# Transposes of an expert tile issued in two groups instead of five

## What was changed

TensorE now issues `turn_h(t, 1)` right behind `turn_h(t, 0)`, and `turn_h(t, 2)`, `turn_h(t, 3)` and `turn_x(t + 1)` together between the first and the second down step. ScalarE and VectorE take their copies in the matching order, and the splits of weight units 6 and 7 move behind the parts of x.

```diff
--- before.py
+++ after.py
@@ -466,14 +466,14 @@
                 gate_up(t, 1, e)
                 gate_up(t, 2, e)
                 turn_h(t, 0)
+                turn_h(t, 1)
                 gate_up(t, 3, e)
-                turn_h(t, 1)
                 down(t, 0, e)
                 turn_h(t, 2)
+                turn_h(t, 3)
+                turn_x(t + 1)
                 down(t, 1, e)
-                turn_h(t, 3)
                 down(t, 2, e)
-                turn_x(t + 1)
                 down(t, 3, e)
 
             pe.wait_ge(S["tiles_ready"], 1)
@@ -626,14 +626,14 @@
                 split(2, 3)
                 silu(t, 2)
                 h_hi(t, 0)
+                h_hi(t, 1)
                 split(4, 5)
                 silu(t, 3)
-                h_hi(t, 1)
                 split(6)
                 h_hi(t, 2)
-                split(7)
                 h_hi(t, 3)
                 x_hi(t + 1)
+                split(7)
                 y_out(t)
                 split(8, 9)
 
@@ -893,15 +893,14 @@
                 split(2, 3)
                 h_mul(t, 2)
                 h_lo(t, 0)
+                h_lo(t, 1)
                 split(4)
                 h_mul(t, 3)
-                h_lo(t, 1)
                 split(5)
                 h_lo(t, 2)
-                split(6)
                 h_lo(t, 3)
-                split(7)
                 x_lo(t + 1)
+                split(6, 7)
                 split(8, 9)
 
             for unit in (8, 9):
```

## The program it belongs to

```python
x = x + jnp.tanh(g_xattn[0]) * attention(layernorm(x), ctx, mask)
logits = layernorm(x) @ router_w.T            # 8 experts, the best 2 of each token
h13 = einsum('bsh,ehi->bsei', layernorm(x), w13)   # w13: 8 x 512 x 2048
gate, up = split(h13, 2)
y = einsum('bsei,eih->bseh', silu(gate) * up, w2)  # w2: 8 x 1024 x 512
x = x + jnp.tanh(g_ffn[0]) * sum over the two experts of weight * y
```

## Where the time went without the edit

| | before |
|---|---|
| median time | 443.83 us |
| profiled execution, its own time | 444.56 us |
| span of its profile | 443.0 us |
| TensorE busy | 377.5 us (85%) |
| VectorE busy | 232.8 us (53%) |
| ScalarE busy | 190.9 us (43%) |
| TensorE granted clock, 145 to 400 us | 1.00 of full speed |
| share of TensorE in the chain that ended last | 73% |

### Profiler output for the unedited kernel

The page is one execution under the profiler, slowest core; times in us unless marked ns, Lnnn a source line. Parts: engine busy times, 40 slices in busy tenths (PEclk is TensorE's granted clock), DMA queues, the critical chain, the costliest instruction groups (busy, mean ns, idle before and its releaser), DMA issues.

```text
span 443.0 us, 7148 instructions
## 1 busy us (share of the span) xinstructions
PE 377.5 (85%) x1984; PEld 277.5 (63%) x1985; DVE 232.8 (53%) x512; ACT 190.9 (43%) x314; POOL 122.6 (28%) x214
## 2 busy tenths in 40 slices
PE   2979989753019999999899999999999999999990
PEld 2335444431017787877778777787787877878770
DVE  2227777756741287356974126644852873665120
ACT  1124333444711286267962136725642852672220
POOL 2313444454231022330503303043041222314301
PEclk9969979965558999999999999999999999999996
DMA  8967889711039377639796204861871765201111
GB/s 261 367 214 257 301 256 359 252 44 53 0 87 409 122 191 249 221 64 346 238 384 235 38 9 104 320 220 33 285 291 39 206 258 193 47 0 30 28 19 15
DMA packets 17554, 78.01 MB, mean 176 GB/s; under 512 B 3618, under 2 KB 4770, under 8 KB 10372
## 3 DMA queue, kind: packets, MB, share of 16 engines
q1 hardware_dynamic: 11060, 66.79, 42.4%
q0 software_dynamic: 4720, 7.78, 8.9%
q10 hardware_dynamic: 1760, 3.28, 2.2%
HBM read 71.20 MB, written 7.54 MB: 178 GB/s over the span
## 4 chain that ended last, share of the span: by engine, by line
PE 73%; DVE 8%; issue 6%; DMA 4%; POOL 3%; ACT 2%; DVEq 1%; SPq 0%; ACTq 0%; POOLq 0%
PE scp L459 20%; PE turnA L439 20%; PE turnB L439 19%; PE kvp L308 3%; PE kvp L446 3%; DMA mask_u<-in_mask_dram 2%; PE scp L426 2%; DVE w13l L785 2%; DMA xg<-xn_d,gidx 1%; DVE x L749 1%; POOL lists_d L969 1%; PE turnA L364 1%; DVE bn L752 1%; DVEq L854 1%; PE scp L333 1%
## 5 line engine op out<-in xcount | busy, mean ns | idle before, releaser
L785 DVE TENSOR_TENSOR w13l<-stage,w13h 128x1024 fp32r<-128x1024 f32 x64 | 76.4, 1218 | 3.8 <-ACT w13h L562 3.3
L562 ACT ACTIVATE w13h<-stage 128x1024 fp32r<-128x1024 f32 x64 | 64.5, 1051 | 0.1
L439 PE MATMUL turnA<-w13h,xTh 128*128 128x512 f32 x128 | 52.9, 413 | 5.0 <-DVE xTl L868 5.0
L459 PE MATMUL scp<-w2h,hTh 128*128 128x512 f32 x128 | 55.7, 435 | 1.2 <-DVE hTl L879 1.2
L439 PE MATMUL turnB<-w13h,xTh 128*128 128x512 f32 x128 | 51.9, 405 | 0.0
L439 PE MATMUL turnA<-w13h,xTl 128*128 128x512 f32 x128 | 51.2, 400 | 0.0
L439 PE MATMUL turnA<-w13l,xTh 128*128 128x512 f32 x128 | 51.0, 399 | 0.0
L439 PE MATMUL turnB<-w13h,xTl 128*128 128x512 f32 x128 | 50.6, 395 | 0.0
L459 PE MATMUL scp<-w2l,hTh 128*128 128x512 f32 x128 | 50.6, 395 | 0.0
L439 PE MATMUL turnB<-w13l,xTh 128*128 128x512 f32 x128 | 50.6, 395 | 0.0
L459 PE MATMUL scp<-w2h,hTl 128*128 128x512 f32 x128 | 50.2, 392 | 0.0
(11 more groups left out here) (162 smaller groups left out, 614.8 us busy)
## 6 DMA issues: line engine op xcount, KB each, us to landing
stage<-in_w_dram SPq DMA_DIRECT2D x48, 1024.0 KB, 7.4
ctx_t<-in_ctx_dram SPq DMA_DIRECT2D x8, 1444.0 KB, 9.7
x_t<-in_x_dram SPq DMA_DIRECT2D x8, 200.0 KB
xT_t<-in_xT_dram SPq DMA_DIRECT2D x8, 200.0 KB, 9.5
out_dram<-x ACTq DMA_DIRECT2D x8, 200.0 KB
xn_d<-xn ACTq DMA_DIRECT2D x8, 200.0 KB
stage<-in_wout_dram SPq DMA_DIRECT2D x1, 1024.0 KB, 11.9
ent_next<-lists_d POOLq DMA_DIRECT2D x17, 1.0 KB, 2.0
```

What stands on the lines that cost most here:

```text
L439: mm = pe.matmul(region, xp[:, c, :], wp[:, q, c, :], start=(c == 0 and i == 0), stop=(c == HC - 1 and i == 2))
L459: mm = pe.matmul(scp[:, 512:512 + H], hp[:, q, j * P:(j + 1) * P], wp[:, q * QC + j, :], start=(q == 0 and j == 0 and i == 0), stop=(q == ...
L562: act.activation(dst, src, ACT.Copy).then_inc(S["w_hi"], 1)
L785: dve.tensor_tensor(lo, raw, hi.bitcast(F32), ALU.subtract).then_inc(S["w_lo"], 1)
```

## Expected

The prediction took TensorE to bound the expert stage. Its terms, 3.5 + 1.5 - 0.6 = 4.4 us, nearer 5 with the fuller first matmul after each wait, gave 439.0 us, range 436.0 to 442.0 us.

## Measured

Faster: a run takes 1.4% less time than it did.

| | before | after |
|---|---|---|
| median | 444.28 us (443.51 to 445.29, 6 runs) | 438.34 us (437.29 to 439.12, 6 runs) |
| ratio, 95% interval | | 0.9863 (0.9843 to 0.9884) |
| span of the profile | 443.0 us | 435.7 us |
| TensorE busy | 377.5 us (85%) | 372.8 us (86%) |
| VectorE busy | 232.8 us | 231.4 us |

The kernel became 5.9 us faster, 1.4%. Between 145 and 405 us the granted clock of TensorE is 1.00 in both traces, so the clock has no part in what changed there.

What follows compares the result with a forecast made beforehand.

Steps and rivals of the forecast that it cites:

- Fewer groups bring almost nothing: Expert stage, TensorE: two transposes take 0.22 us, 0.11 us each, so entering and leaving a group costs about nothing.
- At the eight boundaries within an expert the wait for the low part of x goes: Tile boundaries within an expert: 18 matmuls cover the copies of x, so the full 0.44 us goes, 3.5 us.
- At the seven between experts TensorE's sequencer, which also works through the loop over experts, may be what remains: Boundaries between experts: the sequencer reads two loop bounds and may remain, so half the gain counts, 1.5 us.
- The expert with a single tile loses 0.6 us: Single-tile expert: 1.5 us stall for h's second product, old 1.2 us wait goes, short fourth-product wait; 0.6 us lost.

Runs made afterwards that it cites:

- x later: The kernel before with the transposes of x in the middle of the last down step, 3 matmuls behind them instead of 6: 453.35 us, ratio 1.0196.

## Review

### Why the prediction was right, and where a term of it missed

The main cause of the faster kernel: two things stood late in a tile, and the change moved both forward, which closed the 15 gaps between the last matmul of a tile and the first of the next from 0.59 to 0.72 us down to 0.23 us, the plain distance of two matmuls. One is the copy of the next tile's x to its low part, which that first matmul waits for. With the transposes of x 3 matmuls earlier and nothing else changed, the kernel took 440.15 us beside 444.12 us, and the gaps within an expert closed. The other is the last pair of h transposes, and with it the last low part of h. Moved forward on top of that, it closed the seven gaps between experts as well, and the kernel took 437.4 us.

The prediction was 439.0 us, within 436.0 to 442.0 us, and 438.34 us were measured. Point by point:

- *Fewer groups bring almost nothing.* Right. With h in two groups and x left in its old place the kernel took 443.39 us beside 444.12 us, at the edge of the noise. With five groups kept and x earlier, a tile with no pause ahead of it or behind it took 18.03 us, as a tile of the change with its two groups.
- *At the eight boundaries within an expert the wait for the low part of x goes, 0.44 us each.* Right in kind. The 0.44 us were read at a boundary between two experts; within an expert the gap fell from 0.60 to 0.23 us, 0.37 us, and the first matmul after a pause, which held up the next by 0.1 us, runs at the plain pace too: tiles of 18.52 to 18.55 us became 18.03 us, 0.5 us each.
- *At the seven between experts TensorE's sequencer, which also works through the loop over experts, may be what remains; half is counted, 0.22 us each.* The limit was real, the size was wrong. Tiles of 18.54 to 18.65 us became 18.03 us, 0.5 to 0.6 us each. What holds the sequencer is the wait for the last low part of h, ahead of the last down step: 2.6 us later comes the first matmul behind the loop over experts, in every kernel and boundary where this binds. The change moved that low part forward as well, to 3.4 us ahead (3.1 us behind the single-tile expert), so the loop is hidden and the full gap goes. With the last pair of h transposes put back late in the changed kernel, x left early, the gaps between experts rose to 1.09 to 1.15 us and the kernel took 442.75 us. The prediction took the loop's cost as something that the change leaves alone. The cost stays, but it starts to run earlier.
- *The expert with a single tile loses 0.6 us: its second pair of h transposes stalls 1.5 us for the second product of h, the old wait of 1.2 us goes, and a short wait for the fourth product comes.* Right in kind: a wait of 1.8 us took the place of the one of 1.2 us, and no wait for the fourth product showed. The tile gained 0.2 us where its neighbours gained 0.5 to 0.6 us, so 0.3 to 0.4 us were lost.
- *Not in the sum: the gather, the DMA that brings the next tile's rows of x.* The transposes of x need these rows, and they now ask for them 2.8 us sooner. In the tile behind the single-tile expert, where the gather took 8.6 us from issue to landing and the read of its list 5.9 us ahead of it, TensorE waited 1.0 us and the tile took 19.19 us. With the transposes of x one down step later (still 12 matmuls behind them) it took 18.08 us and the kernel 436.86 us.

So the term for the boundaries between experts was mis-sized (1.5 us counted for seven, 3.4 us measured at the six besides the single-tile expert's), and a loss of 1.1 us was missed. The two partly cancel, so it is in part luck that 439.0 us lie only 0.7 us from the measured 438.34 us. The other terms held within about 0.4 us.

By the Trainium skill, "Perfetto Trace Analysis", section "Sequencer Loop", a sequencer puts engine instructions into a queue and executes control instructions itself. The trace agrees as far as it goes: the loop's work hides behind matmuls that were issued before it (0.23 us of gap with the low part of h 3.4 us ahead), and shows when the wait ahead of them ends late (1.09 to 1.15 us of gap in the kernel with the last pair put back). By "Runtime: NRT & Kernel Launch" of the Trainium skill, section "Instruction fetch mechanics", a taken branch out of the fetched window must fetch its target first. The traces speak against such a fetch here: in the kernel before and in the two others that show the 2.6 us, the profile records no instruction transfer from 170 us on, and the last six boundaries between experts still show 2.57 to 2.62 us. But the profile doesn't say which engine such a transfer is for. The two reads of loop bounds were not varied, so what the 2.6 us consist of stays open.

### What to carry to other kernels

A gap at the end of a loop body can have two causes that end close together: the data of the next body, and the time that the engine's sequencer needs for the loop after its last wait. Taking away one shows the other: here the data alone gave 4.0 us, and both gave 6.7 us. So place the last wait of a body, not only the last copy, early enough; and move a producer only as far forward as its consumer needs, since each step more asks for its own inputs sooner (12 matmuls behind the transposes of x were as good as 18, without the wait for the gather).

### What the runs showed of the hardware

- From the end of the last awaited VectorE instruction to TensorE's first matmul behind the two nested loops: 2.57 to 2.64 us, at all seven boundaries between experts, with the transposes of x 3 matmuls earlier, and also with the last pair of h transposes put back late in the changed kernel. Within the inner loop alone 1.70 us caused no gap, so that loop costs at most that.
- The wait for a VectorE result, with nothing else in the way, ends 0.23 us after that instruction does (the low part of x to the first matmul: in the kernel before within an expert, and at nearly all boundaries with h in two groups alone and with x later).
- 128 by 128 float32 transposes follow each other every 0.11 us, though each is drawn 0.27 us long, and going to and from weight matmuls costs nothing that a tile's length shows (18.03 us with five groups and with two). By the Trainium skill, "TensorE: Matmul & The Clock Gate", section "Part 4: PE-mode transpose", a 128 by 128 transpose of bf16 takes about 275 ns within a kernel. The rows here, in float32, have 272 ns for the length of one; their pace is the 0.11 us above.
- The releaser that the profile names can be a bystander: at gaps that the sequencer caused it named a weight split that ended last, and in another kernel "issue".
